# A fused attention and ternary feed-forward kernel: loops written out on every engine, and another order of its attention heads

### What does this kernel compute?

```python
# x: (8, 512, 256); H = 16, DH = 64; latents of 128
h = layernorm(x) * ln_scale + ln_bias
c_q, c_kv = h @ w_down_q.T, h @ w_down_kv.T
q, k, v = heads(c_q @ w_up_q.T), heads(c_kv @ w_up_k.T), heads(c_kv @ w_up_v.T)
q, k = rope(q), rope(k)                                    # all 64 dims
attn = softmax(q @ k.T / sqrt(64))
x = layernorm(x + (merge(attn @ v) @ w_out.T + x))         # _layernorm, eps 1e-5
h = silu(x @ w1.T * s1) * (x @ w2.T * s2)                  # 256 -> 1024
h = gelu(h @ h1.T * sh1)                                   # 1024 -> 1024, exact gelu
h = gelu(h @ h2.T * sh2)
x = layernorm(x + h @ w3.T * s3)                           # 1024 -> 256
```

### What does the change do?

All loops are written out: the middle six sequences of attention and the three passes of the network become straight code on every engine, so that all wait values are constants. Inside a head, TensorE does the first transposes ahead of the next head's first scores, and the fourth transposes ahead of the second value product; ScalarE takes the first pt_hi ahead of the copy of the previous head's value product; VectorE takes the first pt_lo ahead of the next head's first maximum, and has a place between them. The tables put most small pieces at other heads and places, the pieces of the two norms and the looks at the network's weights among them. GpSimd takes the low parts of the rotation and the sums of value parts in a slightly different order, and the DMA queue stores and loads the residual rows earlier. The step that masks the collected low bits moves from a table entry into the last look. The diff's core (left out are renamed calls, the removed "low" branch, and further swaps of the same kind on GpSimd):

```diff
--- before.py
+++ after.py
@@ -70,58 +70,58 @@
 
 
 PE_PLACES = [
-    {4: [('rb', 7)], 6: [('qk', 0, 0, 2)], 8: [('out', 1, 0)]},
-    {2: [('qk', 0, 1, 2)], 8: [('qk', 1, 0, 2)], 9: [('v', 0, 1)]},
-    {3: [('out', 1, 1)], 6: [('rb', 0)], 8: [('out', 1, 2)], 10: [('qk', 1, 1, 2)]},
-    {4: [('qk', 0, 0, 3)], 8: [('out', 1, 3)], 10: [('hT', 0)]},
-    {4: [('rb', 1)], 8: [('qk', 0, 1, 3)]},
-    {2: [('v', 1, 1)], 7: [('qk', 1, 0, 3)], 9: [('hT', 1)]},
-    {3: [('qk', 1, 1, 3)], 4: [('rb', 2)], 8: [('c', 0)]},
-    {2: [('v', 2, 1)], 5: [('v', 3, 1)], 8: [('c', 1)]},
-    {4: [('qk', 0, 0, 0)], 7: [('rb', 3)], 9: [('qk', 0, 1, 0)]},
-    {4: [('qk', 1, 0, 0)], 8: [('v', 0, 0)]},
-    {4: [('rb', 4)], 8: [('qk', 1, 1, 0)]},
-    {3: [('v', 1, 0)], 8: [('qk', 0, 0, 1)]},
-    {1: [('qk', 0, 1, 1)], 3: [('rb', 5)], 8: [('out', 0, 0)]},
-    {4: [('v', 2, 0)], 8: [('out', 0, 1)]},
-    {0: [('qk', 1, 0, 1)], 4: [('rb', 6)], 8: [('out', 0, 2)], 10: [('qk', 1, 1, 1)]},
-    {2: [('v', 3, 0)], 8: [('out', 0, 3)]},
+    {3: [('qk', 0, 0, 2)], 6: [('rb', 7)], 8: [('out', 1, 0)], 9: [('qk', 0, 1, 2)]},
+    {2: [('v', 0, 1)], 6: [('qk', 1, 0, 2)], 9: [('qk', 1, 1, 2)]},
+    {5: [('out', 1, 1)], 8: [('out', 1, 2)]},
+    {1: [('rb', 0)], 3: [('hT', 0)], 6: [('qk', 0, 0, 3)], 8: [('qk', 0, 1, 3)]},
+    {2: [('hT', 1)], 4: [('v', 1, 1)], 8: [('out', 1, 3)], 10: [('rb', 1)]},
+    {6: [('v', 2, 1)], 8: [('qk', 1, 0, 3)]},
+    {1: [('v', 3, 1)], 4: [('qk', 1, 1, 3)], 6: [('rb', 2)], 8: [('c', 0)]},
+    {8: [('c', 1)]},
+    {3: [('qk', 0, 0, 0)], 5: [('v', 0, 0)], 8: [('rb', 3), ('qk', 0, 1, 0)]},
+    {8: [('out', 0, 0)]},
+    {2: [('qk', 1, 0, 0)], 6: [('rb', 4)], 8: [('qk', 1, 1, 0)]},
+    {3: [('qk', 0, 0, 1)], 8: [('out', 0, 1)]},
+    {2: [('qk', 0, 1, 1)], 6: [('rb', 5)], 8: [('v', 1, 0)]},
+    {6: [('out', 0, 2)], 8: [('out', 0, 3)]},
+    {2: [('v', 2, 0)], 5: [('qk', 1, 0, 1)], 8: [('rb', 6)], 9: [('qk', 1, 1, 1)]},
+    {8: [('v', 3, 0)]},
 ]
 ACT_PLACES = [
-    {4: [('hi', 1, 1), ('qk', 0, 0, 2)]},
-    {2: [('qk', 0, 1, 2)], 6: [('qk', 1, 0, 2)]},
-    {0: [('v', 0, 1)], 3: [('hi', 0, 2)]},
-    {1: [('qk', 1, 1, 2)], 4: [('qk', 0, 0, 3)]},
-    {0: [('hi', 1, 2)], 7: [('qk', 0, 1, 3)]},
-    {3: [('v', 1, 1)], 5: [('qk', 1, 0, 3)], 7: [('hi', 0, 3)]},
-    {2: [('qk', 1, 1, 3)]},
-    {0: [('c', 0)], 2: [('v', 2, 1)], 4: [('v', 3, 1)], 7: [('hi', 1, 3)]},
-    {0: [('c', 1)], 4: [('qk', 0, 0, 0)], 7: [('qk', 0, 1, 0)]},
-    {4: [('qk', 1, 0, 0)]},
-    {0: [('v', 0, 0)], 4: [('hi', 0, 0)], 7: [('qk', 1, 1, 0)]},
-    {4: [('v', 1, 0)]},
-    {0: [('qk', 0, 0, 1)], 1: [('qk', 0, 1, 1)], 4: [('hi', 1, 0)]},
-    {3: [('v', 2, 0)]},
-    {1: [('qk', 1, 0, 1)], 4: [('hi', 0, 1)]},
-    {0: [('qk', 1, 1, 1)], 2: [('v', 3, 0)]},
+    {3: [('qk', 0, 0, 2), ('hi', 1, 1)], 7: [('qk', 0, 1, 2)]},
+    {2: [('v', 0, 1)], 5: [('qk', 1, 0, 2)]},
+    {2: [('qk', 1, 1, 2), ('hi', 0, 2)]},
+    {5: [('qk', 0, 0, 3)]},
+    {0: [('qk', 0, 1, 3)], 1: [('hi', 1, 2)], 3: [('v', 1, 1)]},
+    {4: [('v', 2, 1)]},
+    {0: [('qk', 1, 0, 3), ('hi', 0, 3)], 1: [('v', 3, 1)], 3: [('qk', 1, 1, 3)], 7: [('c', 0)]},
+    {},
+    {0: [('c', 1)], 2: [('hi', 1, 3), ('qk', 0, 0, 0)], 3: [('v', 0, 0)]},
+    {0: [('qk', 0, 1, 0)]},
+    {0: [('hi', 0, 0)], 3: [('qk', 1, 0, 0)]},
+    {0: [('qk', 1, 1, 0)], 3: [('qk', 0, 0, 1)], 7: [('hi', 1, 0)]},
+    {3: [('qk', 0, 1, 1)], 7: [('v', 1, 0)]},
+    {},
+    {0: [('hi', 0, 1)], 2: [('v', 2, 0)], 4: [('qk', 1, 0, 1)], 7: [('qk', 1, 1, 1)]},
+    {7: [('v', 3, 0)]},
 ]
 DVE_PLACES = [
-    {3: [('rb', 7)], 6: [('out', 1, 0)]},
-    {0: [('ln', 1, 0), ('rinv', 0)], 3: [('ln', 1, 1)], 6: [('v', 0, 1)]},
-    {2: [('ln', 1, 2), ('out', 1, 1)], 4: [('rb', 0)], 5: [('ln', 1, 3)], 6: [('out', 1, 2)]},
-    {0: [('ln', 1, 4), ('rinv', 1)], 3: [('ln', 1, 5)], 6: [('out', 1, 3)]},
-    {0: [('hT', 0)], 4: [('rb', 1)]},
-    {0: [('ln', 2, 0), ('ln', 2, 1)], 3: [('v', 1, 1)]},
-    {0: [('rinv', 2), ('ln', 2, 2), ('hT', 1)], 3: [('rb', 2)], 6: [('ln', 2, 3)]},
-    {0: [('c', 0)], 2: [('v', 2, 1)], 4: [('v', 3, 1), ('ln', 2, 4)], 6: [('rinv', 3), ('c', 1)]},
-    {5: [('rb', 3)], 6: [('look', 0)]},
-    {2: [('rinv', 4)], 6: [('ln', 2, 5)]},
-    {0: [('v', 0, 0)], 4: [('rb', 4)]},
-    {0: [('look', 1)], 4: [('v', 1, 0)]},
-    {0: [('rinv', 5)], 3: [('rb', 5)], 6: [('look', 2)]},
-    {0: [('out', 0, 0)], 3: [('v', 2, 0)], 6: [('out', 0, 1), ('rinv', 6)]},
-    {3: [('rb', 6)], 6: [('out', 0, 2)]},
-    {3: [('v', 3, 0)], 6: [('rinv', 7), ('out', 0, 3)]},
+    {4: [('rb', 7), ('ln', 1, 0)], 5: [('out', 1, 0)], 6: [('ln', 1, 1)]},
+    {0: [('ln', 1, 2)], 2: [('v', 0, 1)], 6: [('rinv', 0), ('ln', 1, 3), ('ln', 1, 4)]},
+    {1: [('ln', 1, 5)], 3: [('out', 1, 1)]},
+    {0: [('out', 1, 2), ('rb', 0)], 2: [('hT', 0)]},
+    {0: [('rinv', 1)], 1: [('hT', 1)], 3: [('v', 1, 1)], 6: [('out', 1, 3), ('ln', 2, 0)]},
+    {0: [('rb', 1)], 2: [('ln', 2, 1)], 4: [('v', 2, 1)], 6: [('rinv', 2)]},
+    {0: [('ln', 2, 2), ('ln', 2, 3), ('ln', 2, 4), ('v', 3, 1)], 3: [('rb', 2)]},
+    {0: [('rinv', 3)], 3: [('c', 0)]},
+    {0: [('ln', 2, 5), ('c', 1)], 3: [('v', 0, 0)], 4: [('rb', 3)]},
+    {0: [('rinv', 4)], 6: [('out', 0, 0), ('look', 0)]},
+    {4: [('rb', 4)]},
+    {3: [('rinv', 5)], 6: [('out', 0, 1)]},
+    {0: [('look', 1)], 4: [('rb', 5)], 6: [('v', 1, 0)]},
+    {4: [('out', 0, 2)], 6: [('rinv', 6)]},
+    {0: [('out', 0, 3), ('look', 2)], 2: [('v', 2, 0)], 5: [('rb', 6)]},
+    {6: [('rinv', 7), ('v', 3, 0)]},
 ]
 LN_PIECE = 4
 
...
@@ -129,7 +129,7 @@
 OF_NEXT = PROLOGUE + PROLOGUE_LATE
 LN_OF = {1: 1, 2: -1}
 
-IN_LAST = {("v", 0, 0): ("x", 0), ("v", 1, 0): ("x", 1), ("v", 2, 0): ("low",), ("v", 3, 0): ("flag",)}
+IN_LAST = {("v", 0, 0): ("x", 0), ("v", 1, 0): ("x", 1), ("v", 3, 0): ("flag",)}
 LAST_USE = [key for places in PE_PLACES for place in places.values() for key in place][-1]
 
 HI_OF_NEXT = 3
...
@@ -347,11 +347,11 @@
         x1_v = x1_dram.rearrange("b p (t d) -> b p t d", t=TT)
         out_v = out.rearrange("b (t p) d -> b p t d", p=P)
 
-        def seqs(eng, body, prologue):
+        def seqs(body, prologue):
 
             prologue()
             body(0, first=True)
-            with eng.Fori(1, NB - 1) as b:
+            for b in range(1, NB - 1):
                 body(b)
             body(NB - 1, last=True)
 
...
@@ -502,20 +502,20 @@
                 moves(b, 0, 2)
                 moves(b, 1, 2)
                 moves(b, 0, 3)
+                if not first:
+                    store_x1(b - 1)
                 load_look(b, 0, last)
+                if not first:
+
+                    sp.wait_ge(x1_stored, 16 * b)
+                    load_xr(b)
                 moves(b, 1, 3)
                 if last:
                     load_network()
-                if not first:
-                    store_x1(b - 1)
                 load_look(b, 1, last)
                 if not last:
                     moves(b + 1, 0, 0)
                 load_look(b, 2, last)
-                if not first:
-
-                    sp.wait_ge(x1_stored, 16 * b)
-                    load_xr(b)
                 if not last:
                     moves(b + 1, 1, 0)
                 if not last:
...
@@ -681,8 +681,7 @@
 
                 def place(h, i):
                     for key, of in keys(PE_PLACES, h, i, first, last):
-                        if key[0] != "low":
-                            misc(b + of, key)
+                        misc(b + of, key)
 
                 def next_scores(h, pair):
                     if h + 1 < H:
...
@@ -691,10 +690,9 @@
                         scores(b + 1, 0, pair)
 
                 for h in range(H):
-                    place(h, 0)
+                    transposes(b, h, 0)
+                    place(h, 1)
                     next_scores(h, 0)
-                    place(h, 1)
-                    transposes(b, h, 0)
                     place(h, 2)
                     transposes(b, h, 1)
                     place(h, 3)
...
@@ -704,16 +702,15 @@
                     place(h, 5)
                     values(b, h, 0)
                     place(h, 6)
+                    transposes(b, h, 3)
                     values(b, h, 1)
-                    place(h, 7)
-                    transposes(b, h, 3)
                     place(h, 8)
                     values(b, h, 2)
                     place(h, 9)
                     values(b, h, 3)
                     place(h, 10)
 
-            seqs(pe, body, prologue)
+            seqs(body, prologue)
             last_in_body = before[0]
 
             def tail(i):
...
@@ -834,9 +831,9 @@
 
                 for h in range(H):
                     place(h, 0)
+                    pt_his(b, h, 0)
+                    place(h, 1)
                     copy_prev(h)
-                    place(h, 1)
-                    pt_his(b, h, 0)
                     place(h, 2)
                     pt_his(b, h, 1)
                     place(h, 3)
...
```

(43 more changed lines are left out.)

### What does the profiler show before the change?

One profiled execution on the slowest core, in us unless ns is written; L12 is line 12 of the kernel. 1 busy time (PEld: TensorE's weight loads), 2 busy tenths in 40 slices (PEclk: granted clock), 3 DMA queues, 4 the chain that ended last, 5 costly groups with the idle time before them and its releaser, 6 DMA issues.

```text
span 1838.2 us, 28820 instructions
## 1 busy us (share of the span) xinstructions
PE 1721.1 (94%) x8513; PEld 1381.7 (75%) x8513; DVE 1204.0 (65%) x2082; ACT 1231.2 (67%) x2494; POOL 704.7 (38%) x500
## 2 busy tenths in 40 slices
PE   5699999999999999989989988999999999999997
PEld 3477767767767767767767866888888888888886
DVE  6578789799799789799799778524242433334142
ACT  3588789788888889889879887534344443534342
POOL 2566666667666667657666661000000000000000
PEclk9899999999999999999999999999999999999999
DMA  5544546536436435545545544600000000000000
GB/s 164 136 111 105 134 94 147 130 89 154 127 89 152 129 92 139 135 99 134 137 101 127 132 104 113 252 12 1 24 24 1 23 0 23 0 23 11 12 12 12
DMA packets 72321, 160.92 MB, mean 88 GB/s; under 512 B 18576, under 2 KB 32144, under 8 KB 70544
## 3 DMA queue, kind: packets, MB, share of 16 engines
q1 hardware_dynamic: 72208, 159.74, 33.6%
HBM read 50.61 MB, written 19.92 MB: 38 GB/s over the span
## 4 chain that ended last, share of the span: by engine, by line
PE 54%; POOL 12%; issue 12%; DVE 10%; SPq 5%; ACT 3%; DMA 2%; DVEq 0%; POOLq 0%; ACTq 0%
PE bank L1207 32%; PE ps_s L619 4%; PE ps_t L632 4%; SPq L413 3%; PE bank_y L1207 3%; POOL hl L402 3%; POOL rm L386 3%; DVE pt_lo L869 3%; PE ps_v L645 3%; PE ps_v L646 2%; SPq L416 2%; PE ps_m L591 2%; DVE negmax L863 2%; POOL ua L1065 2%; POOL rm L385 2%
## 5 line engine op out<-in xcount | busy, mean ns | idle before, releaser
L869 DVE TENSOR_TENSOR pt_lo<-ps_t,pt_hi 128x512 fp32r<-128x512 f32 x512 | 336.8, 684 | 57.5 <-ACT pt_hi L741 55.7
L732 ACT ACTIVATE ex<-ps_s,negmax 128x512 f32<-128x512 f32 x512 | 348.4, 694 | 28.8 <-DVE negmax L863 28.2
L863 DVE TENSOR_REDUCE negmax<-ps_s 128x2 f32<-128x1024 f32 x256 | 311.2, 1216 | 72.9 <-PE ps_s L619 59.8
L741 ACT ACTIVATE pt_hi<-ps_t 128x512 fp32r<-128x512 f32 x512 | 293.1, 600 | 60.1 <-PE ps_t L632 46.5
L632 PE MATMUL ps_t<-ident,ex 128*128 128x128 f32 x2048 | 294.3, 274 | 18.7 <-DVE pt_lo L869 17.9
L632 PEld LDWEIGHTS ps_t<-ident,ex 128*128 128x128 f32 x2048 | 246.3, 141 | 78.2 <-DVE pt_lo L869 30.7
L619 PE MATMUL ps_s<-k_st,q_st 128*128 128x512 f32 x1024 | 294.3, 410 | 6.4 <-DMA k_st<-v_st 5.2
L645 PE MATMUL ps_v<-pt_hi,v_st 128*128 128x512 f32 x512 | 238.8, 466 | 42.2 <-DVE pt_lo L869 40.3
L1313 ACT ACTIVATE whole<-bank,sc 128x512 f32<-128x512 f32 x128 | 87.8, 686 | 249.9 <-PE bank L1207 249.8
L1207 PE MATMUL bank<-act_b,w_r 128*128 128x512 f32 x1024 | 233.4, 389 | 0.0
L1207 PE MATMUL bank<-act_a,w_r 128*128 128x512 f32 x1024 | 233.4, 389 | 0.0
(11 more groups left out here) (151 smaller groups left out, 2466.5 us busy)
## 6 DMA issues: line engine op xcount, KB each, us to landing
k_st<-hl SPq DMA_DIRECT2D x496, 128.0 KB, 2.4
q_st<-hl SPq DMA_DIRECT2D x496, 64.0 KB, 2.0
w_dram<-wf SPq DMA_DIRECT2D x8, 1408.0 KB, 6.4
xn<-wf SPq DMA_DIRECT2D x16, 512.0 KB, 4.1
w_r<-w_dram SPq DMA_DIRECT2D x2, 4096.0 KB, 16.1
xn<-x SPq DMA_DIRECT2D x8, 512.0 KB, 6.8
xr<-x SPq DMA_DIRECT2D x8, 512.0 KB, 4.2
x_dram<-xr SPq DMA_DIRECT2D x8, 512.0 KB, 3.0
```

The source lines that it names most:

```text
L732: nc.scalar.activation(ex[:, h % 2, t, :], ps_s[:, t, :], ACT.Exp, bias=negmax[:, h % 2, t:t + 1], accum_out=rsum[:, h, t:t + 1]).then_inc ...
L741: nc.scalar.activation(pt_hi[:, kt % 2, :], ps_t[:, kt % 2, :], ACT.Copy).then_inc(pt_hi_done, 1)
L863: nc.vector.tensor_reduce(negmax[:, h % 2, 2 * pair:2 * pair + 2], ps_s[:, 2 * pair:2 * pair + 2, :], AX.X, ALU.max, negate=True).then_inc ...
L869: nc.vector.tensor_tensor(pt_lo[:, kt % 2, :], ps_t[:, kt % 2, :], pt_hi[:, kt % 2, :].bitcast(F32), ALU.subtract).then_inc(pt_lo_done, 1)
```

### How long did it take before?

| what | value |
|---|---|
| median of 3 runs | 1845.84 us |
| lowest, highest run | 1842.66, 3458.32 us |
| time of the profiled execution | 1840.43 us |
| its span in the profile | 1838.2 us |
| TensorE busy | 1721.1 us (94%) |
| TensorE weight loads busy | 1381.7 us (75%) |
| VectorE busy | 1204.0 us (65%) |
| ScalarE busy | 1231.2 us (67%) |
| GpSimd busy | 704.7 us (38%) |
| granted TensorE clock, mean | 0.987 of full |

### What happened to the run time?

Change in run time: -0.62%.

The changed kernel takes 1834.39 us (median of 5 runs, 1832.61 to 1836.12) against 1845.84 us before. The ratio is 0.9938, with a 95% interval of 0.9919 to 0.9957. So it is faster by 0.6%, about 11.5 us. The prediction was 1820 us: right in direction, and more than twice too large in size. The one run of 3458.32 us before is not in the ratio.

The account below looks back on a forecast made before the run. TensorE was taken to bound the kernel, nearly in attention and wholly in the network. About 20 us less idle in eight sequences and 5 us from seams, off 1845.84 us, gave 1820 us, range 1786 to 1852 us.

Parts of the forecast that it names:

- The limit: In attention TensorE was taken as nearly the limit, busy 131.25 of about 139 us; in the network, 80.00 of 80 us.
- The gain per sequence: In each repeated attention sequence, TensorE was to idle 2.5 to 3 us less.
- about 20 us in eight: Over eight attention sequences, 2.5 to 3 us less TensorE idle time in each was to give about 20 us.
- The seams: At VectorE's loop seams in attention, six passes would save at most 14 us; a third, 5 us, was counted.
- The mechanism named for the gain: In a head, pt_lo before the next maximum and fourth transposes before the second value product shorten the chain; no separate size.
- The risk from exponentials: At each of 128 heads, waiting for exponentials costs 0.3 us net, 38 us, near 1884 us; chance over 2% slower 0.13.

### Why was the prediction too large?

The prediction was 1820 us, 26 us less than before; the change gave 11.5 us. Its steps one by one, the main cause third:

- **The limit held, nearly.** The prediction took TensorE for the limit, nearly filled in attention and wholly in the network, where written-out loops could give nothing. The network took 671.8 us before and 671.7 us after, with TensorE busy for 80.00 of 80 us both times. That hides two effects of about 1.5 us each: written out, the network took 670.2 us in the run with the later transposes, whose first products ran at full clock, and in the changed kernel the first eight took 3.56 us at half clock, and not 2.09 us. In a repeated sequence of attention 2.8 of the 3.2 us gained came out of TensorE's idle time.
- **The gain per sequence was right in size.** The prediction named 2.5 to 3 us for a sequence; the mean period (from the second product for the latents c in one sequence to the same in the next) fell from 140.02 to 136.79 us, 3.2 us. At this product of the last sequence the kernel was 23.9 us ahead.
- **The step that failed is "about 20 us in eight": one sequence was multiplied by eight, and the last one is not like the others.** It transposes the network's first input in slots of its own, and that input's load is issued by an in-order queue behind 16 moves of k. The new tables put the reader 33.4 us earlier, the load came only 21.1 us earlier, and TensorE's wait grew from 4.1 to 16.5 us. Of the 23.9 us, 16.5 us were lost before the network began: 12.4 us by the growth of this wait, and 4.1 us otherwise, of which 3.7 us stand in the last 14 us of attention, where the new tables leave TensorE less work (busy for 8.64 us against 12.35 us). That the wait is the main cause of the small gain was shown by a run that moved only the two transposes to later heads of the last sequence: 1817.13 us, ratio 0.9867 against 0.9938, 13 us less, with the wait gone and the network beginning 23.9 us ahead of the kernel before. That is within 3 us of the 1820 us predicted, but partly by luck, as the two next steps show.
- **The seams were sized right in the old order and wrong in the new.** The prediction named 5 us for them, as a third of VectorE's gaps, and took six passes; the looped kernel has five gaps, 12.3 us in all, and TensorE waits 5.6 us behind them. Yet in the old order, writing the loops out made the kernel slower, 1850.77 us (ratio 1.0040), because VectorE then came to the norm before its input had landed; with that load issued ahead of the weights' copy, straight code in the old order took 1833.77 us (0.9939). In the new order the seams matter much more: with hardware loops back the kernel took 1854.83 us (1.0060), about 23 us more than with them written out, since VectorE's gap at the seam, directly ahead of pt_lo, lasts 5.2 to 6.0 us where it was 2.4 to 2.7 us, and TensorE waits 3.5 to 4.3 us behind each. So the looped form of this kernel is a loss as it stands, though its one repeated sequence without a seam took 136.1 us.
- **The mechanism named for the gain was half of it.** The prediction said that pt_lo ahead of the maximum, and the fourth transposes ahead of the second value product, shorten the chain. The order inside the head by itself, in the old tables with loops, took 1883.78 us (1.0219) and left TensorE's waits for pt_lo at 58.2 us. The new tables by themselves, written out with the old order, took 1876.32 us (1.0191), with 71.6 us of such waits. Both together have 30.8 us. The forecast priced one part and left out that the small pieces' places had been fitted to the other order.
- **The risk from exponentials did not come.** The prediction's way to a loss was 0.3 us behind the exponentials at each of 128 heads. In the changed kernel's waits (those over 0.15 us) TensorE's products wait once for an exponential ahead of transposes, 2.8 us, in the first head of all.

What stays open: which moves of single pieces in the tables carry the gain, and what the early load of the norm's input is worth in the changed kernel. No run takes these apart.

### What carries over to other kernels?

When a gain per repetition is multiplied by the number of repetitions, look at the first and last one by themselves: a transfer that an in-order queue issues behind other work comes no earlier because its reader does. When the order inside a software pipeline changes, the small pieces fitted between its steps have to be placed anew with it; priced apart, either may look like a loss. A loop seam or a late load is not worth its length on its own engine, but what the engine that sets the time waits behind it: VectorE's gaps of 2.4 to 2.7 us ahead of a maximum cost TensorE 1.0 to 1.3 us, and its gaps of 5.2 to 6.0 us ahead of pt_lo cost 3.5 to 4.3 us.

### What did the runs show of the hardware?

**VectorE's small steps are held while GpSimd works.** In the kernel before, norm steps of 128x4 elements that start while GpSimd runs an instruction last far longer than their twins. The timeline, 498 to 502 us:

```profile
499.55 1.27 POOL L386 TENSOR_TENSOR rm<-rq,cs 128x512 f32<-128x512 f32 x1
...
500.88 0.16 DVE L171 TENSOR_TENSOR ln_t<-ln_y 128x4 f32<-128x4 f32 x1
```

Between these two VectorE ran a step of the same size (ln_y) that started at 499.65 us and took 1.20 us. It ended at 500.85 us, with GpSimd's at 500.82 us. Sorted by whether GpSimd was at work when they started, the last step of a Newton round (the iteration for the norm's inverse square root) took 158 ns on average in 34 cases without and 1194 to 1218 ns in 14 cases with it. In the new tables all 48 of these steps, and all 48 looks at the weights, start where GpSimd is idle. The two groups that changed most, before:

```profile
L1036 DVE TENSOR_TENSOR low_bits<-low_bits,xn 128x512 int32<-128x512 int32 (+1 forms) x48 | 53.7, 1118 | 0.8
...
L171 DVE SCALAR_TENSOR_TENSOR ln_y<-ln_t,ln_y 128x4 f32<-128x4 f32 x48 | 22.3, 464 | 1.2
```

After:

```profile
L1022 DVE TENSOR_TENSOR low_bits<-low_bits,xn 128x512 int32<-128x512 int32 (+1 forms) x48 | 30.9, 644 | 0.8
...
L171 DVE SCALAR_TENSOR_TENSOR ln_y<-ln_t,ln_y 128x4 f32<-128x4 f32 x48 | 7.8, 163 | 1.7
```

These two groups make 37.3 of the 53.7 us less VectorE time (1204.0 to 1150.3); the other steps of the norms fell too, and a few other groups rose a little. The Trainium skill ("SBUF — State Buffer", section "SBUF: two separate sides") says that a VectorE instruction with two SBUF inputs and a GpSimd instruction that reads SBUF take turns at a shared pair of ports, the later one blocked for the whole length of the other; the trace agrees, with ends 0.03 us apart. By itself the saved time is worth nothing: with the new tables and the old order inside the head VectorE was busy for 1151.7 us, and the repeated sequences took 142.4 us on average, where the old tables, written out too, took 142.5 us.

**A loop's seam on VectorE is long and varies with the code.** In the loop with the new order the record of the branch itself lasts 63 ns, and VectorE's next record stands 6.00 us after its start (327.82 to 333.82 us); TensorE's weight loads went on 0.3 us after its own branch. In the old order the first record of the next pass came 2.9 us after the branch. The Trainium skill ("Advanced Engine Details and Errata", section "Control Flow Timing") has about 108 ns for a compare-and-branch. The record here is shorter, 63 ns, and VectorE's idle time at a seam was 2.4 to 6.0 us, so what a seam costs is not the branch itself. What fills the gap no run here shows.

**A short wait of TensorE can cost more than itself.** With the loops of the old order written out, TensorE waited 2.69 us where the looped kernel waited 0.42 us, and resumed at the same time (348.15 and 348.19 us). Behind the longer wait its granted clock was 0.51 over 3.5 us, where it was 1.00 in the looped kernel, and four transposes took 1.11 us and not 0.66 us.
